# The base projection by chunks of weights, with two row tiles kept in SBUF for the last stage

## The edit

Columns 1 to 5 are computed by chunks of weights: for each of a column's eight chunks, all eight tiles get their four matmuls of it, into eight PSUM banks. The weights of a column from the third on replace those of two before chunk by chunk. Tiles 6 and 7 keep their rows (`xr`) and their results of columns 0 to 5 (`Fr`) in SBUF instead of storing and reloading them, and come first in the last stage. There, the evictions of columns 6 and 7 take the biases from a small tile of their own (`b67`), loaded once, and no longer wait for the load of `Fr`; ScalarE waits for it. The sum is made in `Fr` and stored from there; the reloads are issued after the store of the tile two before. At the change of sweeps in the down stage, two half-block loads are issued ahead of the second four stores of `sc_c0`.

```diff
-    Fr = [at("Fr0", 122880, 4096), at("Fr1", 139264, 4096)]
-    X1r = [at("X1r0", 155648, 4096), at("X1r1", 95232, 4096)]
-    fe = [at("fe%d" % i, (49152, 155648)[i // 4] + 2048 * (i % 4), 512) for i in range(8)]
+    Fr = [at("Fr0", 155648, 4096), at("Fr1", 95232, 4096)]
+    fe = [at("fe%d" % i, 49152 + 2048 * i, 512)[:, :] for i in range(4)]
+    fe += [Fr[i // 2][:, 3072 + 512 * (i % 2):3584 + 512 * (i % 2)] for i in range(4)]
+    b67 = at("b67", 87040, 1024)
...
+    FIN = (6, 7, 0, 1, 2, 3, 4, 5)
+    ORDER5 = [(c, i) for c in range(6) for i in range(8)]
+    ORDER5 += [(c, i) for i in FIN for c in (6, 7)]
+    N5 = {ci: n for n, ci in enumerate(ORDER5)}
+
+    BANK5 = [3 + n % 2 for n in range(8)]
+    BANK5 += [(5, 6, 7, 0, 1, 2, 3, 4)[n % 8] for n in range(56)]
+    BEFORE5 = [max([m for m in range(n) if BANK5[m] == BANK5[n]], default=-1)
+               for n in range(64)]
+
+    def fe5(c, i):
+        m = 6 * c + i
+        return fe[m if m < 4 else 4 + m % 4]
...
+            if qp == 1:
+                for idx in range(H0[NP] + 12, H0[NP] + 14):
+                    half_block(idx)
...
-        for idx in range(H0[NP] + 12, H0[2 * NP]):
+        for idx in range(H0[NP] + 14, H0[2 * NP]):
...
-        for i in range(7):
-            if i < 6:
-                e.wait_ge(c_ld, 16 * (i + 2))
-                e.wait_ge(v4, 2 * i + (1 if i < 4 else 2))
-                e.dma_start(c0r[C0BUF[i + 2]][:, :], sc_c0[i + 2]).then_inc(c_ld, 16)
+            e.dma_start(sc_f[i][:, c * 512:(c + 1) * 512], fe5(c, i)).then_inc(
+                (f0_st if m < 4 else f_st)[m % 4], 16)
+
+        for i in range(6):
+            e.wait_ge(c_ld, 16 * (i + 2))
+            e.wait_ge(v4, 2 * i + (1 if i < 4 else 2))
+            e.dma_start(c0r[C0BUF[i + 2]][:, :], sc_c0[i + 2]).then_inc(c_ld, 16)
             e.wait_ge(v4, 2 * i + 2)
             e.dma_start(sc_x1[i], xr[i % 3][:, :]).then_inc(x_st[i % 3], 16)
-        store_f(0)
-        store_f(1)
-        e.wait_ge(v4, 16)
-        e.dma_start(sc_x1[7], xr[7 % 3][:, :]).then_inc(x_st[7 % 3], 16)
-
-        for n in range(2, 48):
-            store_f(n)
+
+        for n in range(48):
+            if n % 8 < 6:
+                store_f(n)
             if n % 8 == 7 and n < 40:
+                e.wait_ge(v5e, n + 1)
                 e.dma_start(bias[:, :], bb_bc[:, (n // 8 + 1) * 512:(n // 8 + 2) * 512]).then_inc(
                     bi_ld, 16)
+        e.wait_ge(p5, 48)
+        e.dma_start(b67[:, :], bb_bc[:, 3072:4096]).then_inc(b67_ld, 16)
         for j in range(4):
             e.wait_ge(f0_st[j], 16)
-            e.wait_ge(f_st[j], 16 * 11)
-        e.wait_ge(v5n, 48)
+            e.wait_ge(f_st[j], 16 * 8)
         for j in range(3):
-            e.wait_ge(x_st[j], 16 * (3 if j < 2 else 2))
-        for i in range(8):
-            b = i % 2
-            if i == 0:
-                e.wait_ge(a4n, 16)
-                e.wait_ge(v4s, 36)
-            if i == 1:
-                e.wait_ge(p4r, 8)
-            if i >= 2:
-                e.wait_ge(v5o, 4 * (i - 2) + 4)
-                e.wait_ge(o_st, 64 * (i - 1))
-            e.dma_start(Fr[b][:, 0:3072], sc_f[i]).then_inc(F_ld[b], 16)
-            e.dma_start(Fr[b][:, 3072:4096], bb_bc[:, 3072:4096]).then_inc(F_ld[b], 16)
-            e.dma_start(X1r[b][:, :], sc_x1[i]).then_inc(X_ld[b], 16)
-            if i >= 1:
-                store_out(e, i - 1)
-        store_out(e, 7)
-        e.wait_ge(o_st, 64 * 8)
+            e.wait_ge(x_st[j], 32)
+        for pos in range(8):
+            store_out(e, pos)
+            if pos < 6:
+                b, i = pos % 2, FIN[pos + 2]
+                e.dma_start(xr[b][:, :], sc_x1[i]).then_inc(X_ld[b], 16)
+                e.wait_ge(o_st[b], 64 * (pos // 2 + 1))
+                e.dma_start(Fr[b][:, 0:3072], sc_f[i]).then_inc(F_ld[b], 16)
+        for b in range(2):
+            e.wait_ge(o_st[b], 64 * 4)
...
-            if c >= 2:
-                e.wait_ge(p5, 8 * (c - 2) + 8)
+            if c == 2:
+                e.wait_ge(p5, 8)
             for q in range(8):
+                if c >= 3:
+                    e.wait_ge(p5w, 8 * (c - 3) + q + 1)
...
+        def free5(n):
+            if BEFORE5[n] >= 0:
+                e.wait_ge(v5e, BEFORE5[n] + 1)
...
+        def base_by_chunks(c):
+
+            for q in range(8):
+                e.wait_ge(w_ld[c % 2][q], 16 * (c // 2 + 1))
+                for i in range(8):
+                    if q == 0:
+                        free5(N5[c, i])
+                    for kc in range(4 * q, 4 * q + 4):
+                        inst = e.matmul(Pb[BANK5[N5[c, i]]][:, :], x2(i, kc),
+                                        W[c % 2][q][:, (kc % 4) * 512:(kc % 4 + 1) * 512],
+                                        start=(kc == 0), stop=False, skip_group_check=True)
+                    if i == 7:
+                        inst.then_inc(p5w, 1)
+                    if q == 7:
+                        low_rank(c, i)
...
-        for c, i in ORDER5[6:]:
+        for c, i in ORDER5[6:8]:
+            base(c, i)
+            low_rank(c, i)
+        for c in range(1, 6):
+            base_by_chunks(c)
+        for c, i in ORDER5[48:]:
...
+            if pos >= 2:
+                e.wait_ge(F_ld[pos % 2], 16 * (pos // 2))
...
+        def last_rows(pos):
+            if pos >= 2:
+                e.wait_ge(X_ld[pos % 2], 16 * (pos // 2))
             for q in range(4):
+                e.wait_ge(a5o, 4 * pos + q + 1)
+                part = Fr[pos % 2][:, q * 1024:(q + 1) * 1024]
+                TT(part, part, xr[pos % 2][:, q * 1024:(q + 1) * 1024], ALU.add).then_inc(v5o, 1)
...
+        m, pos = 6 * c + i, (n - 48) // 2
         e.wait_ge(p5, n + 1)
         if c < 6:
             e.wait_ge(bi_ld, 16 * (c + 1))
             if 4 <= n < 8:
                 e.wait_ge(x_st[2], 32)
-            if n >= 8:
-                e.wait_ge(f_st[n % 4], 16 * (n // 4 - 1))
-            src, dst = bias[:, :], fe5(n)[:, :]
+            if i < 6 and m >= 8:
+                e.wait_ge(f_st[m % 4], 16 * (m // 4 - 1))
+            src = bias[:, :]
+            dst = fe5(c, i) if i < 6 else Fr[i - 6][:, c * 512:(c + 1) * 512]
         else:
-            e.wait_ge(F_ld[i % 2], 32 * (i // 2 + 1))
-            src = dst = Fr[i % 2][:, 512 * c:512 * (c + 1)]
-        e.tensor_tensor(dst, Pb[bank5(n)][:, :], src, ALU.add).then_inc(v5e, 1)
+            e.wait_ge(b67_ld, 16)
+            if pos == 0:
+                for j in range(4):
+                    e.wait_ge(f_st[j], 16 * 8)
+            if pos >= 2:
+                e.wait_ge(o_st[pos % 2], 64 * (pos // 2))
+            src = b67[:, (c - 6) * 512:(c - 5) * 512]
+            dst = Fr[pos % 2][:, 512 * c:512 * (c + 1)]
+        e.tensor_tensor(dst, Pb[BANK5[n]][:, :], src, ALU.add).then_inc(v5e, 1)
```

More of the change, by code:

```diff
@@ L163, in build_core_program @@
     X_ld = [S("x1_loaded_%d" % i) for i in range(2)]
-    o_st = S("out_stored")
+    o_st = [S("out_stored_%d" % i) for i in range(2)]
+    b67_ld = S("last_bias_loaded")
     p0 = S("pe_turns")
@@ L172, in build_core_program @@
     p5 = S("pe_base")
+    p5w = S("pe_weights_used")
     v0 = S("dve_stats")
@@ L287, in build_core_program, with store_out @@
     OP = {1: 0, 2: 1, 4: 2, 5: 3, 6: 4, 7: 5, 3: 6}
[L290 to L299, removed]
+    FIN = (6, 7, 0, 1, 2, 3, 4, 5)
[9 more added lines that the diff above has]
+        return fe[m if m < 4 else 4 + m % 4]
     RB = ((2, 0), (2, 1), (2, 2), (5, 0), (6, 0), (6, 1), (6, 2), (7, 0))
     C0BUF = (0, 1, 0, 1, 0, 1, 2, 3)
-    ORDER5 = [(c, i) for c in range(6) for i in range(8)]
-    ORDER5 += [(c, i) for i in range(8) for c in (6, 7)]
     END3 = 28 * NG
-    def store_out(e, i):
-        t = TILES[i]
+    def store_out(e, pos):
+        t = TILES[FIN[pos]]
         for q in range(4):
-            e.wait_ge(v5o, 4 * i + q + 1)
+            e.wait_ge(v5o, 4 * pos + q + 1)
             e.dma_start(out_hbm[t * 128:(t + 1) * 128, q * 1024:(q + 1) * 1024],
-                        X1r[i % 2][:, q * 1024:(q + 1) * 1024]).then_inc(o_st, 16)
+                        Fr[pos % 2][:, q * 1024:(q + 1) * 1024]).then_inc(o_st[pos % 2], 16)
     def sync(e):
@@ L381, in store_f @@
             c, i = ORDER5[n]
+            m = 6 * c + i
             e.wait_ge(v5e, n + 1)
-            e.dma_start(sc_f[i][:, c * 512:(c + 1) * 512], fe5(n)[:, :]).then_inc(
-                (f0_st if n < 4 else f_st)[n % 4], 16)
-        for i in range(7):
-            if i < 6:
-                e.wait_ge(c_ld, 16 * (i + 2))
-                e.wait_ge(v4, 2 * i + (1 if i < 4 else 2))
-                e.dma_start(c0r[C0BUF[i + 2]][:, :], sc_c0[i + 2]).then_inc(c_ld, 16)
+            e.dma_start(sc_f[i][:, c * 512:(c + 1) * 512], fe5(c, i)).then_inc(
+                (f0_st if m < 4 else f_st)[m % 4], 16)
@@ L642, in turns @@
                 inst.then_inc(p4, 1)
+        def free5(n):
+            if BEFORE5[n] >= 0:
```

(75 more changed lines are left out.)

## The program it belongs to

```python
# x: 8192 rows x 4096, f32; _layernorm over a row, eps 1e-5
x = x + _layernorm(_L0_attn_ref(_layernorm(x), ...))   # router-free part: gate/up/power terms, then down products
x = x + _layernorm(_L0_ffn_ref(_layernorm(x), W_base, b_base, W_router, A, B))

def _L0_ffn_ref(x, W_base, b_base, W_router, A, B):
    base = xf @ W_base.T + b_base                     # 4096 x 4096
    logits = xf @ W_router.T
    rw, sel = jax.lax.top_k(logits, TOP_K)            # 2 of 8 experts
    rw = jax.nn.softmax(rw, axis=-1)
    w = jnp.einsum('tk,tke->te', rw, onehot)
    h = jnp.einsum('td,erd->ter', xf, A)              # rank 16
    lora = jnp.einsum('ter,te,eor->to', h, w, B) * SCALING
    return base + lora
```

## The kernel as it stood

| | before |
|---|---|
| time, median of 3 runs | 4630.26 us (4516.74 to 4865.92) |
| profiled execution, its own time | 4523.67 us |
| profiled execution, its span (slowest core) | 4522.1 us |
| spans of the 8 cores | 4491.1 to 4522.1 us |
| TensorE busy | 4254.1 us, 94% |
| VectorE busy | 2257.5 us, 50% |
| ScalarE busy | 482.8 us, 11% |
| data moved, mean rate of the core | 676.27 MB, 150 GB/s |
| matmuls of the base projection (`P<-W,X`, line 657), x1792 | mean 384 ns |
| `W<-w_b_p` loads, 512 KB each, x64 | median 15.8 us to landing |

### Profiler output for the unedited kernel

The page is one execution under the profiler, slowest core; times in us unless marked ns, Lnnn a source line. Parts: engine busy times, 40 slices in busy tenths (PEclk is TensorE's granted clock), DMA queues, the critical chain, the costliest instruction groups (busy, mean ns, idle before and its releaser), DMA issues.

```text
span 4522.1 us, 56049 instructions; the slowest of 8 cores (4491.1 to 4522.1 us)
## 1 busy us (share of the span) xinstructions
PE 4254.1 (94%) x20024; PEld 1954.1 (43%) x20024; DVE 2257.5 (50%) x3179; ACT 482.8 (11%) x687; POOL 270.7 (6%) x515
## 2 busy tenths in 40 slices
PE   5999999999999999999999999979999998489975
PEld 3444444444444444444444444434444443344432
DVE  6455454533333333333566666766666668531124
ACT  5212111111111111111000000000000000410012
POOL 0000000000000000000000000000000000000000
PEclk8999999999999999999999999989999999699987
DMA  7778777766666666667787787777677675964568
GB/s 196 134 128 151 121 151 128 130 113 104 102 113 104 101 114 104 101 114 118 176 171 154 164 174 160 172 189 162 161 166 165 161 173 144 290 149 115 116 196 297
DMA packets 143401, 676.27 MB, mean 150 GB/s; under 512 B 16288, under 2 KB 16288, under 8 KB 113696
## 3 DMA queue, kind: packets, MB, share of 16 engines
q0 software_dynamic: 73584, 367.10, 51.1%
q1 hardware_dynamic: 69552, 305.60, 19.6%
HBM read 913.22 MB, written 116.00 MB: 228 GB/s over the span
## 4 chain that ended last, share of the span: by engine, by line
PE 88%; DMA 8%; DVE 2%; issue 1%; SPq 0%; ACT 0%; DVEq 0%; POOL 0%; POOLq 0%; ACTq 0%
PE P L565 45%; PE P L624 35%; PE P L657 7%; DMA xr<-x_in 2%; DMA hs<-sc_blk 1%; DMA Fr<-bb_bc 1%; DMA c0r<-sc_c 1%; DMA W<-w_b_p 1%; DVE X1r L1176 1%; DMA out<-X1r 1%; DMA sc_x<-xr 1%; PE P L662 0%; DVE bn L1147 0%; DVE st L875 0%; DVE xr L1261 0%
## 5 line engine op out<-in xcount | busy, mean ns | idle before, releaser
L624 PE MATMUL P<-ru,hs 128*128 128x512 bf16 x4288 | 969.1, 380 | 33.9 <-DMA hs<-sc_blk 30.7
L1114 DVE TENSOR_TENSOR C<-P,C 128x512 f32<-128x512 f32 x1056 | 712.2, 690 | 505.8 <-PE P L624 504.6
L624 PE MATMUL P<-Tu,hs 128*128 128x512 bf16 x3216 | 733.3, 379 | 0.6 <-DVE C L1114 0.6
L624 PEld LDWEIGHTS P<-ru,hs 128*128 128x128 bf16 x4288 | 420.1, 98 | 543.9 <-issue 40.7
L624 PEld LDWEIGHTS P<-Tu,hs 128*128 128x128 bf16 x3216 | 314.7, 98 | 380.4 <-issue 1.9
L657 PE MATMUL P<-W,X 128*128 128x512 bf16 x1792 | 405.4, 384 | 38.8 <-DMA W<-w_b_p 35.9
L961 DVE TENSOR_TENSOR Ut<-P,Ut 128x512 f32<-128x512 f32 x117 | 80.6, 689 | 532.5 <-PE P L565 532.5
L565 PE MATMUL P<-S2x,Tm 128*128 128x512 bf16 x1376 | 313.1, 381 | 5.5 <-DVE S2x L904 5.5
L565 PE MATMUL P<-A11x,raw 128*128 128x512 bf16 x1376 | 314.1, 382 | 0.8 <-ACT A12x L747 0.8
L565 PE MATMUL P<-A12x,raw 128*128 128x512 bf16 x1376 | 312.9, 381 | 0.0
L565 PE MATMUL P<-S4x,raw 128*128 128x512 bf16 x1376 | 311.0, 379 | 0.0
(11 more groups left out here) (142 smaller groups left out, 2607.8 us busy)
## 6 DMA issues: line engine op xcount, KB each, us to landing
ru<-w_dn_p POOLq DMA_DIRECT2D x268, 512.0 KB, 16.1
hs<-sc_blk SPq DMA_DIRECT2D x268, 448.0 KB, 10.8
raw<-w_fg_p POOLq DMA_DIRECT2D x78, 1024.0 KB, 11.3
raw<-w_fu_p POOLq DMA_DIRECT2D x78, 1024.0 KB, 10.8
sc_blk<-blk SPq DMA_DIRECT2D x67, 896.0 KB, 7.2
W<-w_b_p POOLq DMA_DIRECT2D x64, 512.0 KB, 15.8
xr<-x_in SPq DMA_DIRECT2D x11, 2048.0 KB, 21.4
sc_x<-xr SPq DMA_DIRECT2D x8, 2048.0 KB, 24.2
```

What stands on the lines that cost most here:

```text
L624: inst = e.matmul(Pb[banks[BANK[k]][j]][:, :], hs[hidx % 18][:, o:o + 128], w, start=(u == 0 and k in FIRST), stop=(u == np_ - 1), skip_gr ...
L1114: TT(dst, src, dst, ALU.add).then_inc(v3, 1)
```

## Expected

The prediction took DMA bytes to bound the last stage: 21 us to the first store plus 116 us of transfers, about 137 us. From 4522 us, less 69 there and 15 earlier, came 4438, given as 4440 us, range 4415 to 4480.

## Timing with the edit

The edit saved 1.3% of the run time.

| | before | after |
|---|---|---|
| undisturbed executions, time | 4516.27, 4516.74 us | 4456.95, 4457.61 us |
| median of all executions (lowest to highest) | 4573.5 us (4516.27 to 4865.92), 4 | 4662.86 us (4456.95 to 5209.92), 4 |
| profiled execution: span of the slowest core | 4522.1 us (core 5) | 4456.1 us (core 1) |
| last stage, from the end of column 5 to the end, over the cores | 196 to 206 us, median 200 | 147 to 152 us, median 149 |
| its beginning (end of column 5), median of the cores | 4303 us | 4294 us |

The ratio of the undisturbed executions is 0.9869, 95% interval [0.9826, 0.9911]: 1.3% less time. In two of the four executions of either kernel the cores of one die or of both ran at a lower granted clock, so the medians over all four say nothing of the change, and the times from here on are of the other executions.

The account below looks back on a forecast made before the run.

Parts of the forecast that it names:

- The pace of TensorE and the early weights: Last stage: with column 7's weights loaded during column 5, TensorE alone would end its last 16 groups in 114 us.
- What binds the stage: Last stage: before, a loop of load, eviction and store, about 22 us a tile; after, moving 38.8 million bytes.
- The rate of the DMA: Last stage: from 298 GB/s at busy share 0.83, some 335 GB/s may be reached, so 38.8 MB take 116 us.
- the way to the other side: Last stage: DMA falls to 174 GB/s, bytes take 223 us, end near 4545 us; slower by over 2% had chance 0.03.
- The first store: Last stage: the first output store can't start before about 21 us into the stage.
- What comes earlier: Before the last stage: 12 us gained from half-block loads at the change of sweeps, some 3 us from fewer middle-stage stores.
- The 3 us of the middle stage: Middle stage: fewer stores there were to give some 3 us.
- The sum: Whole kernel: 4522 us less 69 for the last stage and 15 for earlier gains, 4438 us.
- Within 2%: Whole kernel: time changes by no more than 2% either way, chance 0.60.

## Review

### Why the prediction was right in its direction and too low in its time

**The main cause of the gain.** The last stage (from the end of column 5 to the end) fell from 200 to 149 us in the median of the cores. 34.5 of these 50 us lie ahead of the first output store, which came 59 us into the stage before and comes 24 us into it now; 15.5 lie behind it (140.5 to 125 us), of which 3.1 MB less to move account for 10. Ahead of it the main cause is that column 7's weights (4.2 MB) and the reloads of the first two tiles (7.3 MB), which used to be asked for together when the stage began, no longer stand in front of that store. These were put back into the changed kernel, together with 3.1 MB of loads into an unread tile, in place of the bias loads that the kernel before repeats for every tile, while evictions stayed free of the wait for reloads. It then took 4510.5 to 4517.6 us instead of 4457, the first output store came 60 to 66 us into the stage, and the stage took 199.5 us: all 50 us were gone. By ratios to the kernel before, each taken on one chip, 0.9% of the gain of 1.3% was gone.

**It is the coincidence that costs.** In the median of the stage the weights alone asked for late cost 13 us, the two tiles reloaded alone 9, the 3.1 MB alone 10: 32 us in sum. Together they cost 50. On the slowest cores the last of column 7's weights landed 25.5 us after the first was asked for when they were late alone, 50.4 us beside the reloads, and 45.6 us in the kernel before.

**The pace of TensorE and the early weights** (said: 114 us for the last 16 groups once column 7's weights come during column 5): right. Groups follow each other at 7.12 us, and no load of weights is in the chain that ended last.

**What binds the stage** (said: before the change a loop of load, eviction and store, 22 us a tile; after it the bytes): borne out for after as far as tried, and in the main not for before. The old loop was broken and another took its place at 19 us a tile, with stores whose last piece lands after 13 instead of 4.8 us. When I opened that loop too, by giving the reloads to another engine and the sum an earlier place, the time stayed at 4458.6 to 4461.1 us; and 3.1 MB more made the stage 10 us longer at an unchanged rate of some 310 GB/s, though the queue waited for these loads too. For before: with all bytes back but no wait for reloads, the stage was as long as in the kernel before (199.5 against 200). Behind the first store it took 137 us against 140.5, so at equal bytes the new order without the wait was worth some 4 us there. In time 0.38% [0.01%, 0.76%], some 17 us (10 by the plain medians), were left of the whole gain; putting the two half-block loads of the down stage back behind the stores of the sums, alone, cost 6.5. The kernel before with only its wait taken out was not run, so what the wait cost there by itself stays open. In the new order of reloads the wait costs much: put in alone it made 34 to 41 us, 29 by the ratios.

**The rate of the DMA** (said: 298 GB/s at a busy share of 0.83, so some 335 may be reached, and 38.8 MB take 116 us): this step failed, and it is the largest miss of the sum. The share rose to 0.99 and the rate was 309 GB/s: the bytes took 126 us. Dividing 298 by 0.83 would give 359; for its 335 the forecast gives no reason. A share of 0.83 was not 17% of room. The rate didn't fall to 174 GB/s either, which was feared as the way to the other side. The Trainium skill warns of this reading in Perfetto Trace Analysis, section "Identifying the Most-Contended Engine": with 16 DMA engines, occupancy misleads, and the use of memory bandwidth is to be read instead. The traces agree: from before to after the share rose from 0.82 to 0.99, the rate only from 290 to 309.

**The first store** (said: 21 us into the stage): 24 us, as the first tile's sum stands behind the next tile's first eviction and its own scaling. With the sum moved ahead of that eviction, the store came at 22 us.

**What comes earlier** (said: 12 us from the half blocks and 3 us from fewer stores in the middle, so the stage begins at 4301 us): half right. TensorE's wait at the change of sweeps fell by 10 us in the median, since the delayed stores of the sums now hold VectorE and through it TensorE. With these two loads put back behind the stores alone, the time was 6.5 us longer in the one execution that there is: the last stage began 10 us later, but was 4 us shorter. The stage begins at 4305.5 us on the slowest core, and in the median over the cores 9 us earlier than before, not 15. The 3 us of the middle stage were not measured by themselves.

**The sum.** Forecast 4438 (given as 4440), measured 4456 as the span: 4.5 us from the later beginning of the stage, 3 from the first store, 10 from the rate of the DMA. The three errors go the same way, so none was made up by another. The 4457 us lie in the range of 4415 to 4480; the median of all four executions, 4662.86 us, lies outside it. "Within 2%" was held the likeliest case, and it came.

### What to carry to other kernels

Where a last stage is full of transfers, count its bytes and ask what must land before the first output can leave; move those transfers into the stretch before, where the DMA has room, and keep in SBUF what comes first. Don't divide a rate by its busy share to find the rate that could be had; compare rates of the busiest stretches. When a chain is a loop of transfers, see what happens to its members if it is opened: here the landing of a store's last piece went from 13 to 19 us and nothing was gained. And when a load is added to measure what bytes cost, look whether the queue that issues it waits for it.

### What the runs showed that I had not expected

- The DMA's busy share moved more than its rate: 290 GB/s at 0.82 before, 309 at 0.99 after, 302 at 0.97 with all bytes back. But an order of waits can lower both: with evictions waiting for reloads in the new order it was 248 GB/s at 0.76 to 0.81.
- With column 7's weights late, 7.8 us of waiting moved the first store by 14 us; the granted clock averaged 0.77 and 0.89 in the two windows of 20 us there.
- With evictions waiting for reloads the last stage took 181 to 183 us on cores 0, 1, 4 and 5, and 160 to 166 us on cores 2, 3, 6 and 7: neighbours had like times. With all bytes back and this wait on top it was the other way round, 212 to 215 us on cores 0, 1, 4 and 5 and 232 to 238 on the rest. Counted from each core's own first instruction, the two cores of a slow pair began the stage 18 to 21 us apart, in both kernels, and those of the other pairs 7 to 11. The Trainium skill, HBM Reference, section "Specifications (TRN2)", states that the cores of a pair share their memory's bandwidth. The like times of neighbours agree with it, but that the offset within a pair makes the difference was not tried.
